# Gate weights turned on VectorE, and the last expert's sum in two pieces, in the mixture-of-experts stage of a decoder kernel

### What is the reference?

```python
# B, S, H, F, E, R, TOPK = 4, 256, 128, 512, 4, 4, 2
cur = x
for r in range(R):
    flat = cur.reshape(-1, h)
    logits = flat @ Wg[r] + bg[r]
    vals, idx = jax.lax.top_k(logits, TOPK)
    w = jax.nn.softmax(vals, axis=-1)
    cw = jnp.sum(jax.nn.one_hot(idx, E, dtype=flat.dtype) * w[..., None], axis=1)
    hmid = jax.nn.gelu(jnp.einsum('nh,ehf->enf', flat, W1) + b1[:, None, :])
    y = jnp.einsum('enf,efh->enh', hmid, W2) + b2[:, None, :]
    out = jnp.einsum('ne,enh->nh', cw, y)
    cur = cur + out.reshape(b, s, h)
```

### Which lines change?

`gate_b` writes the 16 gate values of a token into a zeroed 128x32 tile, ordered by expert and then tile, and VectorE transposes that in 32x32 blocks. Four DMAs then write 16 partitions each to DRAM; the broadcast is as before, the first one with a wait of its own. The TensorE transposes, the ScalarE copy and TensorE's waits on it are gone. In the last round the first half's tokens are transposed back before the last `up`, into bank 6, and no longer wait for the last gelu parts. The last unit's `combine` and its addition to the tokens are done on VectorE in two pieces of 256 tokens, each followed by its own transposes, its addition to `x` and its store; GpSimd leaves out that unit.

```diff
-                sp.wait_ge(s("ff1_ctev"), 1 + Hf + 1)
-                sp.dma_start(gates[hf], cwT[:, hf, :]).then_inc(s("ff1_gates"), 16)
-                sp.wait_ge(s("ff1_gates"), 16 * (Hf + 1))
+                sp.wait_ge(s("ff1_cwt"), Hf + 1)
+                for j in range(P // QUAD):
+                    rows = gates[hf].rearrange("e (n j r) -> j (e n) r", j=P // QUAD, r=QUAD)[j]
+                    sp.dma_start(rows, cwt[QUAD * j:QUAD * j + 4 * E1, hf, :]).then_inc(s("ff1_gates"), 16)
+                sp.wait_ge(s("ff1_gates"), 64 * (Hf + 1))
+                if Hf == 0:
+                    sp.wait_ge(s("xa1_pv"), G + G * B)
...
-            for hf in range(2):
-                n = slice(4 * hf, 4 * hf + 4)
-                sp.wait_ge(s("final"), hf + 1)
+            for part, n in enumerate((slice(0, 4), slice(4, 6), slice(6, 8))):
+                sp.wait_ge(s("final"), part + 1)
                 sp.dma_start(rows[:, n, :], x[:, n, :]).then_inc(s("stored"), 16)
...
-            with pool.Fori(0, R1) as r:
-                round_(r)
+            with pool.Fori(0, R1 - 1) as r:
+                round_(r, 2 * E1)
+            round_(R1 - 1, 2 * E1 - 1)
...
-            def gate_rows(Hf, hf, bank=7):
-                act.wait_ge(s("ff1_ct"), Hf + 1)
-                act.activation(cwT[:, hf, :], ps[0:E1, bank, :], ACT.Copy).then_inc(s("ff1_ctev"), 1)
...
-                v.scalar_tensor_tensor(cw[:, 0:m], dif[:, 0:m], 1.0, selh[:, 0:m], ALU.add, ALU.mult
-                                       ).then_inc(s("ff1_cwd"), 1)
+                own.step(v.scalar_tensor_tensor(cwq[:, 0:m].rearrange("p (e n) -> p n e", n=4),
+                                                dif[:, 0:m].rearrange("p (n e) -> p n e", e=E1), 1.0,
+                                                selh[:, 0:m].rearrange("p (n e) -> p n e", e=E1), ALU.add, ALU.mult))
+                v.transpose(cwt[:, hf, :], cwq[:, :]).then_inc(s("ff1_cwt"), 1)
...
+            def combine_last(U, u):
+
+                dve.wait_ge(s("ff1_dn"), 2 + U + 1)
+                dve.wait_ge(s("ff1_pad"), 2 + U)
+                for part in range(2):
+                    c = slice(part * T, part * T + T)
+                    own.step(v.scalar_tensor_tensor(yw[:, u % 2, c], ps[:, 4 + u % 2, c], b2[:, u % E1:u % E1 + 1],
+                                                    cwb[:, u, c], ALU.add, ALU.mult))
+                    xs = cur[:, HALF + part * T:HALF + part * T + T]
+                    v.tensor_tensor(xs, xs, yw[:, u % 2, c], ALU.add).then_inc(s("ff1_pad"), 1)
...
+            def summed_tokens(part):
+
+                dve.wait_ge(s("fin_T"), 1 + part + 1)
+                xb = x[:, 4 + TPB * part:4 + TPB * part + TPB, :]
+                v.tensor_tensor(xb, xb, ps[:, 7 - part, 0:TPB * D].rearrange("p (n d) -> p n d", d=D), ALU.add
+                                ).then_inc(s("final"), 1)
...
+                    if last and u == 6:
+                        add_experts()
...
             def logits(Hf, hf, r, bank=7):
-                pe.wait_ge(s("ff1_ctev"), Hf + 1)
+                if not isinstance(Hf, int) or Hf > 0:
+                    pe.wait_ge(s("ff1_cwt"), Hf)
...
-            def gate_rows(Hf, bank=7):
-                pe.wait_ge(s("ff1_cwd"), Hf + 1)
-                for n in range(4):
-                    last = pe.transpose(ps[0:E1, bank, n * P:n * P + P], cw[:, n * E1:n * E1 + E1], ident[:, :])
-                last.then_inc(s("ff1_ct"), 1)
...
-            def tokens_first(hf):
-
-                pe.wait_ge(s("ff1_pad"), 2 + 2 * E1 * R1 - (1 - hf) * E1)
-                pe.wait_ge(s("ff1_glo"), 4 + FC * 2 * E1 * R1)
+            def first_half_out():
+
+                pe.wait_ge(s("ff1_pad"), 2 + 2 * E1 * R1 - E1)
                 for n in range(4):
-                    tile = 4 * hf + n
-                    last = pe.transpose(ps[:, hf, n * P:n * P + P], cur[:, tile * P:tile * P + P], ident[:, :])
+                    last = pe.transpose(ps[:, 6, n * P:n * P + P], cur[:, n * P:n * P + P], ident[:, :])
                 last.then_inc(s("fin_T"), 1)
+
+            def second_half_out():
+
+                pe.wait_ge(s("final"), 1)
+                for part in range(2):
+                    pe.wait_ge(s("ff1_pad"), 2 + 2 * E1 * R1 + part)
+                    for n in range(TPB):
+                        at = HALF + (TPB * part + n) * P
+                        last = pe.transpose(ps[:, 7 - part, n * P:n * P + P], cur[:, at:at + P], ident[:, :])
+                    last.then_inc(s("fin_T"), 1)
...
                     if u == 3:
-                        pe.wait_ge(s("ff1_ctev"), 1 + H0 + 2)
                         pe.wait_ge(s("ff1_xs"), H0 + 2)
                     if u == 7 and not last:
-                        pe.wait_ge(s("ff1_ctev"), 1 + H0 + 3)
                         pe.wait_ge(s("ff1_xs"), H0 + 3)
+                    if last and u == 6:
+                        first_half_out()
                     if not (last and u == 7):
                         up(U0 + u + 1, u + 1)
-                    if u == 2:
-                        gate_rows(H0 + 1)
-                    if u == 6 and not last:
-                        gate_rows(H0 + 2)
-                    if last and u == 7:
-                        tokens_first(0)
                     down(U0 + u, u)
...
-            tokens_first(1)
+            second_half_out()
```

More of the change, by code:

```diff
@@ L127, in decoder_kernel @@
         w2lo = sb("w2lo", [P, E1, FC, D], f32r)
-        cwT = sb("cwT", [E1, 2, HALF])
+        cwq = sb("cwq", [P, QUAD])
+        cwt = sb("cwt", [P, 2, QUAD])
         stats = sb("stats", [P, NT, 6])
@@ L336, in _ @@
             rows = out.rearrange("(n p) d -> p n d", p=P)
-            for hf in range(2):
-                n = slice(4 * hf, 4 * hf + 4)
-                sp.wait_ge(s("final"), hf + 1)
+            for part, n in enumerate((slice(0, 4), slice(4, 6), slice(6, 8))):
+                sp.wait_ge(s("final"), part + 1)
                 sp.dma_start(rows[:, n, :], x[:, n, :]).then_inc(s("stored"), 16)
-            sp.wait_ge(s("stored"), 32)
+            sp.wait_ge(s("stored"), 48)
         @block.gpsimd
@@ L490, in _, with round_ @@
             cur = xnT
-            def round_(r):
-                for u in range(2 * E1):
+            def round_(r, units):
+                for u in range(units):
                     U, hf = 2 * E1 * r + u, u // E1
@@ L508, in _ @@
                 act.sem_inc(s(L + "_oT"), 1)
-            act.sem_inc(s("ff1_ctev"), 1)
             for name, dst, src in (("ident", ident[:, :], "ident"), ("ctx", ctxT[:, :], "ctxT"),
@@ L784, in round_ @@
                 for u in range(u0, 2 * E1):
[L785 to L788, removed]
                     if not (last and u == 7):
@@ L794, in round_ @@
                         gate_tanh(H0 + 2)
-            def first_gate_rows():
-                gate_rows(0, 0, 6)
-                gelus(0, 0, (1,))
             attention("xa1", True,
@@ L802, in _ @@
                        6: lambda: act.activation(warm[:, :], one_row[:, :], ACT.Gelu_apprx_tanh),
-                       7: lambda: gate_tanh(0), 9: lambda: gelus(0, 0, (0,)), 10: first_gate_rows,
+                       7: lambda: gate_tanh(0), 9: lambda: gelus(0, 0, (0,)), 10: lambda: gelus(0, 0, (1,)),
                        12: lambda: gelus(0, 0, (2,)), 15: lambda: gelus(0, 0, (3,))},
@@ L966, in attention @@
                 dve.wait_ge(s(L + "_res"), TPB * B + TPB)
+            own.mark(v.memset(cwq[:, :], 0.0))
             dve.wait_ge(s("const"), 6)
@@ L1179, in first_split, with gate_b @@
                 split_cur(0)
-            def gate_b(Hf):
+            def gate_b(Hf, hf):
                 m = 4 * E1
                 dve.wait_ge(s("ff1_th"), Hf + 1)
-                v.scalar_tensor_tensor(cw[:, 0:m], dif[:, 0:m], 1.0, selh[:, 0:m], ALU.add, ALU.mult
-                                       ).then_inc(s("ff1_cwd"), 1)
+                own.step(v.scalar_tensor_tensor(cwq[:, 0:m].rearrange("p (e n) -> p n e", n=4),
+                                                dif[:, 0:m].rearrange("p (n e) -> p n e", e=E1), 1.0,
+                                                selh[:, 0:m].rearrange("p (n e) -> p n e", e=E1), ALU.add, ALU.mult))
+                v.transpose(cwt[:, hf, :], cwq[:, :]).then_inc(s("ff1_cwt"), 1)
             def split_gelus(U, u, chunks=range(FC)):
@@ L1202, in combine, with add_experts @@
                                        ALU.add, ALU.mult).then_inc(s("ff1_cmb"), 1)
[L1204 to L1208, removed]
+            def combine_last(U, u):
[7 more added lines that the diff above has]
+                    v.tensor_tensor(xs, xs, yw[:, u % 2, c], ALU.add).then_inc(s("ff1_pad"), 1)
+            def add_experts():
+                dve.wait_ge(s("fin_T"), 1)
+                xb = x[:, 0:4, :]
+                v.tensor_tensor(xb, xb, ps[:, 6, :].rearrange("p (n d) -> p n d", d=D), ALU.add).then_inc(s("final"), 1)
```

(23 more changed lines are left out.)

### What did one profiled run look like?

How to read it: one execution, slowest core, us unless ns; L and a number is a source line. 1 busy time by engine, 2 the same in 40 slices (tenths; PEclk the granted TensorE clock), 3 DMA queues, 4 the chain that set the end, 5 groups by cost and what they waited for, 6 DMA issues and landing times.

```text
span 497.1 us, 8261 instructions
## 1 busy us (share of the span) xinstructions
PE 437.7 (88%) x2662; PEld 337.6 (68%) x2662; DVE 342.6 (69%) x977; ACT 308.2 (62%) x605; POOL 134.9 (27%) x204
## 2 busy tenths in 40 slices
PE   1899899978985996589998888999999999999994
PEld 1567677756633875467777656787878787878783
DVE  3466777678687575567778856767767676868663
ACT  1577686532364531336565477778787877787881
POOL 7292300222013000236464521222222222222222
PEclk9999999999997999769999999999999999999998
DMA  8214451000310000001111011011120202020201
GB/s 293 79 32 134 133 155 31 9 1 1 127 44 1 1 0 1 0 22 33 34 33 23 12 28 59 13 74 44 42 72 15 86 0 85 0 85 2 86 0 42
DMA packets 14053, 24.03 MB, mean 48 GB/s; under 512 B 4000, under 2 KB 10784, under 8 KB 12608
## 3 DMA queue, kind: packets, MB, share of 16 engines
q1 hardware_dynamic: 13584, 22.71, 14.4%
q10 hardware_dynamic: 432, 0.85, 0.5%
HBM read 19.29 MB, written 0.59 MB: 40 GB/s over the span
## 4 chain that ended last, share of the span: by engine, by line
PE 37%; issue 7%; DVE 6%; POOL 3%; ACT 2%; POOLq 0%; DVEq 0%
PE ps L1699 5%; PE ps L1735 4%; PE ps L1737 4%; PE ps L1736 4%; PE ps L1701 4%; PE ps L1700 4%; DVE masked L919 2%; POOL xnT L498 2%; PE ps L1402 2%; PE ps L1359 2%; PE ps L1676 1%; PE ps L1369 1%; DVE odif L954 1%; ACT bigr L770 1%; PE ps L1414 1%
## 5 line engine op out<-in xcount | busy, mean ns | idle before, releaser
L1193 DVE TENSOR_TENSOR bigr<-ps,bigr 128x512 fp32r<-128x512 f32 x128 | 86.1, 688 | 51.6 <-ACT ps L771 51.6
L770 ACT ACTIVATE bigr<-ps,b 128x512 fp32r<-128x512 f32 x128 | 89.8, 702 | 32.5 <-PE ps L1701 32.5
L623 ACT ACTIVATE big<-ps 128x512 f32<-128x512 f32 (+1 forms) x128 | 68.9, 549 | 48.7 <-PE ps L1369 47.1
L771 ACT ACTIVATE ps<-ps,b 128x512 f32<-128x512 f32 x128 | 86.6, 677 | 0.0
L498 POOL TENSOR_TENSOR xnT<-xnT,big 128x512 f32<-128x512 f32 x32 | 41.4, 1294 | 148.7 <-DVE big L1201 148.7
L1359 PE MATMUL ps<-bigr,qk 128*128 128x256 f32 (+1 forms) x256 | 63.1, 333 | 7.4 <-DVE nmax L926 2.8
L1359 PEld LDWEIGHTS ps<-bigr,qk 128*128 128x128 f32 x256 | 40.8, 198 | 21.2 <-issue 11.8
L1699 PE MATMUL ps<-k1hi,w1hi 128*128 128x512 f32 x128 | 52.7, 412 | 2.7 <-DVE bigr L1193 2.3
L926 DVE TENSOR_REDUCE nmax<-ps 128x2 f32<-128x512 f32 x64 | 42.7, 688 | 17.3 <-PE ps L1359 16.8
L1735 PE MATMUL ps<-bigr,w2hi 128*128 128x512 f32 x128 | 51.1, 399 | 0.0
L1701 PE MATMUL ps<-k1lo,w1hi 128*128 128x512 f32 x128 | 50.6, 395 | 0.0
(11 more groups left out here) (194 smaller groups left out, 805.2 us busy)
## 6 DMA issues: line engine op xcount, KB each, us to landing
big<-gates SPq DMA_DIRECT2D x8, 1024.0 KB, 4.7
bigr<-qk SPq DMA_DIRECT2D x112, 32.0 KB, 1.8
wi<-in_wi SPq DMA_DIRECT2D x4, 512.0 KB, 4.3
wo<-in_wo SPq DMA_DIRECT2D x4, 512.0 KB, 4.4
big<-in_sel SPq DMA_DIRECT2D x1, 1024.0 KB, 8.7
wo<-in_w SPq DMA_DIRECT2D x1, 1024.0 KB, 4.7
wi<-in_w SPq DMA_DIRECT2D x1, 1024.0 KB, 7.3
x<-in_x SPq DMA_DIRECT2D x1, 512.0 KB, 4.5
```

The costliest lines, as they stand in the source:

```text
L623: act.activation(prob[:, h % 8, c], ps[:, 2 + h % 2, c], ACT.Exp, scale=DH ** -0.5).then_inc(s(L + "_exp"), 1)
L770: act.activation(ghi[:, u % 2, c, :], ps[:, c, :], ACT.Gelu_apprx_tanh, bias=b1[:, u % E1, c:c + 1])
L771: act.activation(ps[:, c, :], ps[:, c, :], ACT.Gelu_apprx_tanh, bias=b1[:, u % E1, c:c + 1]).then_inc(s("ff1_gel"), 1)
L1193: v.tensor_tensor(glo[:, u % 2, c, :], ps[:, c, :], ghi[:, u % 2, c, :].bitcast(f32), ALU.subtract).then_inc(s("ff1_glo"), 1)
```

### How fast was the old version?

| what | value |
|---|---|
| median of three executions | 501.22 us |
| the profiled execution's own time | 498.79 us |
| its span in the trace | 497.1 us |
| TensorE matmul busy over the span | 437.7 us, 88% |
| VectorE, ScalarE, GpSimd busy | 342.6, 308.2, 134.9 us |
| one half round (four units), 392.19 to 416.21 us | 24.02 us |
| in it: matmul, ScalarE, VectorE, GpSimd busy | 23.92, 19.39, 17.26, 5.21 us |
| granted TensorE clock in it | 1.00 |
| transposes of gate weights (L1683), whole run | 32, from 293.4 to 461.1 us |
| last addition to `x` on VectorE (L1208) | starts at 493.64 us, 0.69 us long |
| broadcast of the gate rows (1024 KB written) | 8 times, 4.7 us each to landing |

### Did it help?

The edit saved 1.1% of the run time.

The kernel after took 494.10 us (median of five executions, 490.98 to 496.85), the kernel before 499.31 us in the same comparison (five, 497.89 to 503.16). The ratio is 0.9888, with a 95% interval of 0.9847 to 0.9929: faster by 1.1%, somewhere between 0.7% and 1.5%. The profiled executions differ by more: the spans are 497.1 us before and 489.2 us after.

The account below looks back on a forecast made before the run. The prediction took TensorE to bound the last stage. Savings of 5.5 (seven halves), 0.2 (attention's tail), 0.8 (last round) and 1.1 us (end) sum to 7.6 us, giving 493.8 us, range 490.5 to 497.5 us.

Parts of the forecast that it names:

- Transposes: Last stage, each half round: removing the gate transposes from TensorE's order saves 0.45 us.
- The wait for the copy: Last stage, before the next half's up: TensorE no longer waits for ScalarE's copy, saving 0.33 us a half.
- Both together: Transposes and copy wait: 0.78 us a half, seven times, 5.5 us; the eighth set, in attention's tail, 0.2 us.
- What moves to VectorE should vanish in its slack: Last stage, half round: VectorE has 6.8 us left; its own addition, estimated at 0.35 us, lies off the path.
- Moving the first half's transposes ahead of the last up: Last round: the transposes lose TensorE's idle time waiting for the last low part, but not their own; 0.8 us.
- The new end: Kernel's end: two VectorE pieces shorten the last sum, and half the transposes and last addition follow; 1.1 us in all.
- The way to the other side: Seven halves: late low parts and gate rows add 10.5 us against 7.6 saved, 504 us; slower by over 1%: 0.04.

Follow-up runs that it names:

- the gate part alone: The kernel after with the end of the kernel before put back; 496.39 us median, ratio 0.9896 to the kernel before.
- the new end alone: The kernel before with first half turned back before the last up, last unit summed on VectorE in two pieces, three stores; 496.39 us median, ratio 0.9939.

### Why was the prediction right, point by point?

The main cause of the measured gain: TensorE, which bounds the last stage, lost two things in each half round, the four small transposes of the gate weights (0.38 to 0.45 us) and its wait for ScalarE's copy of them (0.25 to 0.40 us). With the gate part alone (the end of the kernel as it was before), the time from the stage's first logits to the end fell by 4.55 us, and with the new end alone by 2.12 us; with both it fell by 7.15 us, from 208.88 to 201.73 us.

- **Foreseen time, 493.8 us, from a sum of 7.6 us.** The median after is 494.10 us. (The median of 501.22 us less 7.6 gives 493.6; where the other 0.2 us comes from isn't said.) That this is so near is partly luck. 501.22 us lies among the times of the kernel before at the lower of two granted clocks, and the 494.10 us were at the lower one too (below); with other shares of the two, a right sum would have missed by 3 us or more, by my estimate from the 3.7 us between the two groups. The trace, which can be held against the sum, shows 7.15 us from the last stage's first logits on, and in it two errors offset each other in part: the gate part was put 0.8 us too high, and a shorter last store was left out.
- **Transposes, foreseen at 0.45 us a half from the distance of two matmul starts.** Right. Seven sets of transposes put back without any wait cost 3.13 us, 0.45 us each. Taken away from a kernel that had already lost the wait, they were worth 0.38 us.
- **The wait for the copy, foreseen at 0.33 us a half.** Right, a little low in the loop. Without that wait, and with transposes and copy in place, a looped half round fell from 24.05 to 23.65 us, 0.40 us; in the first two the gain was 0.25 us. All seven gave 2.34 us, where seven times 0.33 is 2.3. It had been read at one half round and taken for all; ahead of the first two, TensorE's next matmul started 0.33 us behind the last one, not 0.48.
- **Both together, foreseen at 5.5 us for seven halves and 0.2 us in the attention's tail.** Too high by 0.8 us. Measured from one set of gate logits to the next, the tail gave 0.39 us, the six stretches behind it 4.04 us instead of 4.7, and the last 0.51 us instead of 0.78 (with the gate part alone, from the last logits to the last unit's combine). Nearly all that the six lack is in the first three of them, with 0.57 us each: in the first two the wait had been cheaper, and in the third VectorE paused for 0.28 us in its gate computation (below), and TensorE waited for a low part.
- **What moves to VectorE should vanish in its slack.** Right for what was moved, but the reason given, 6.8 us of idle time in a half round, doesn't carry it. Three small steps put directly behind the moved work in six half rounds changed the time by 0.03 us. The same three steps ahead of the gate computation cost 4.05 us. VectorE's busy time in a half round was nearly the same in both, 17.9 and 18.1 us. In that place 0.16 us of slack are left, not 6.8.
- **Moving the first half's transposes ahead of the last up, foreseen at 0.8 us.** Right. With the new end alone, the time from the last logits to the last unit's combine fell from 39.30 to 38.41 us, 0.89 us.
- **The new end, foreseen at 1.1 us.** 1.3 us, and the nearness is luck: every term of the 1.1 was too high, and one was missing. The sum of the last unit was foreseen at 1.7 us instead of 2.1 and took 1.80 us instead of 2.09: two 256-column steps took 0.48 and 0.42 us, more than half of the 0.75 us of one 512-column combine. The halved transposes gave 0.2 us and the halved last addition 0.27 us. That is 0.8 us. The smaller last store, which had no term in the sum, landed in 1.8 us instead of 2.3 us and gave the other 0.55 us.
- **The way to the other side, late gate rows and late low parts for 504 us.** It did not come. The gate rows' broadcast is issued 3.2 us after the gate values instead of 6.0 us: four writes are issued in 1.70 us, and no transposes, copy or ScalarE queue stand in between. Behind the first half round, where it waited for a low part in the kernel before too, TensorE waited for one in a single half round, for 0.25 us in all.

The Trainium skill, "VectorE: DVE Perf Modes", section "The three transpose paths", says that VectorE turns blocks of 32x32 only; its section "Rules for kernel authors" calls it the fastest for such a block. The trace agrees as far as it goes: the 128x32 transpose took 0.21 us on an engine that had the time, where the four on TensorE cost 0.45 us of the bounding engine. That gate rows may leave as four groups of 16 partitions, since a DMA puts them together again, is what made blocks enough here.

**Why the medians differ by 5.2 us and the traces by 7.2 to 7.9.** The nineteen executions of the kernel before fall in two groups: nine with a mean granted clock of 0.969 to 0.975 took 497.45 to 498.75 us, ten with 0.960 to 0.964 took 501.18 to 503.30 us. In the profiled executions, the lower clock shows in stages ahead of the change: between 200 and 250 us, TensorE was granted 0.83 of full speed in the kernels before and after, and 0.76 in two others, with the gate part alone and with only the wait on the copy taken out, in which the last stage's first logits came at 291.5 and 291.4 us; they came at 287.5 us in the kernel after. Of the five executions after, one had 0.976 and took 490.98 us, four had 0.955 to 0.964 and took 494.10 to 496.85 us; so the two medians mix the clocks in different shares. Within the higher clock the difference is about 7.2 us (498.2 to 491.0), with one execution after; within the lower it is 7.2 us as well (medians of 501.9 and 494.7). So at equal clock the change gives 1.4%, as the traces say, and the 5.2 us between the medians are too little. Why the clock falls in some executions stays open.

### What carries over to other kernels?

On a bounding engine with an unbroken stream, the distance from start to start around a small group of instructions gives its price; here it held within 0.07 us, for work and for waits. Small work of another kind (transposes of 4 columns) belongs on the engine that has room, but the room must be read at the place: what comes behind the moved work, and who waits for it, not the busy share of a half round, in which 0.16 us and 6.8 us of slack look alike. When a chain at the end is cut in pieces, count the last store too.

### What did the runs show of the hardware that was not expected?

- **A small VectorE step in the shadow of GpSimd.** In the timeline of the kernel after:

```profile
378.08 1.30 POOL L502 TENSOR_TENSOR xnT<-xnT,big 128x512 f32<-128x512 f32 x1 [4.30 <-DVE big L1198]
```

```profile
378.12 1.34 DVE L996 TENSOR_TENSOR xn<-lg 128x64 f32<-128x64 f32 x1
379.38 0.21 DVE L997 TENSOR_TENSOR xn<-lg 128x64 f32<-128x64 f32 x1
```

  The compare of 128x64 elements took 1.34 us, and its twin right behind it 0.21 us; it ended within 0.1 us of GpSimd's addition. In the kernels before and after one of the two compares did this in each of the six half rounds, in the chain that ends 0.16 us before TensorE needs it. The subtraction that reads PSUM and SBUF (128x512) took its usual 0.69 us beside GpSimd's additions. The Trainium skill, "SBUF — State Buffer", section "SBUF: two separate sides", says that VectorE with two SBUF inputs and GpSimd exclude each other for a whole instruction; the trace agrees. With three small steps put ahead of the gate computation it was they that took 1.1 us more, and both compares took 0.23 us or less. Taking this 1.1 us away would widen the 0.16 us of slack; in the loop TensorE waits there in one half round only (0.25 us), so little time would come off at once. It wasn't tried.
- **An interruption costs TensorE more than its own time.** Behind a wait the second matmul starts 0.33 us after the first (385.36 to 385.69 with three VectorE steps added ahead of the gate computation, 392.19 to 392.52 in the kernel before) instead of 0.23 us. The prediction counted this at one place. It is not the wait alone: in the kernel after it stands behind the four small matmuls of the logits as well, where nothing is waited for (377.34 to 377.66, 0.32 us).
- **A pause of 0.28 us in VectorE's ordered steps.** In the timeline of the kernel after, in the first pass of the loop:

```profile
357.56 0.17 DVE L1004 TENSOR_REDUCE half_sum<-lsel 128x4 f32<-128x16 f32 x1 [0.28 <-DVE lsel L1003]
...
358.92 2.47 DVE L1190 TENSOR_TENSOR bigr<-ps,bigr 128x512 fp32r<-128x512 f32 x4
```

  It stands at the same instruction in the kernel with the gate part alone and in the one with four transposes of constants added, and not in the kernel before. In the kernel after TensorE then waits for the low part and that half round takes 23.52 us instead of 23.27. With three VectorE steps added behind `gate_b` it is 23.36 us, with a shorter pause one instruction earlier. Its cause stays open.
- **The clock at the very end.** Behind the same 2.18 us without work, TensorE's last four transposes ran in 0.66 us in the kernel before and in 1.04 us in the one with the gate part alone; the clock granted while they ran was 1.00 and 0.56. In the new end TensorE's pauses are 1.13 and 0.36 us, and it was granted 1.00. Why the clock fell in one of two executions with the same pause stays open.
